# Gathering tiles of a graph layer in halves of eight: one landing count, a spread middle stage, and setup chunks in another order

### What is the reference?

```python
def reference(x, src, dst, ...):
    h = jnp.maximum(_layernorm(x), 0.0)
    # layer 0
    seg_sum = segment_sum(h[src], dst)
    counts = segment_sum(ones, dst)
    h_neigh = seg_sum / maximum(counts, 1.0)[:, None]
    x = x + concatenate((h, h_neigh), 1) @ W_left + b_left + h @ W_right
    # layer 1
    h = jnp.maximum(_layernorm(x), 0.0)
    h_raw = h @ W.T + b
    g = h_raw / maximum(norm(h_raw), 1e-12) * (sigmoid(h @ mag_w.T + mag_b) * 1.5)
    scores = g[src] @ a_s + g[dst] @ a_t
    ex = exp(scores - segment_max(scores, dst)[dst])
    agg = segment_sum(g[src] * (ex / (segment_sum(ex, dst)[dst] + 1e-10))[:, None], dst)
    return x + clip_norm(expmap0(g + agg), 0.95)
```

### What does the change do?

A slot of 16 tiles becomes two halves of 8. The gathers of a half are put on a semaphore of their own (`s_rows[h]`), all but the fifth, which goes on the one count `s_mark`; before that fifth gather GpSimd waits until all of the half before has landed, so that a mark tells that every tile ahead of its half is there. `freed_at` has an entry for each half, and GpSimd waits for TensorE once for each half. TensorE waits on `s_mark` alone, at the start of a group for the tiles up to visit 8, and ahead of visit 9 for the rest. A register load of which nothing is used stands ahead of the gather that carries the mark. On VectorE the middle steps move: the bias from visit 4 to 2, the statistics from visit 8 to 9, the scale from 9 to 10, the shift from 10 to 12. In setup the chunks stand between other steps, and a chunk's shifts are computed inside the statistics of the next one; their small tiles live in the space of `acc`.

```diff
+    HG = TG // 2
+    MARK = 4
     FRONT = GROUPS * TG - TILES
     LAST_VISITS = VISITS - (GROUPS - 1) * GV
     VC = -(-VISITS // P)
     VP = VC * P
     SLOTS = 4
     PLACES = SLOTS * TG
-    FIRST_LANDED = 16 * (TG - FRONT)
+    HALVES = 2 * GROUPS
+    CHECK = 8
...
             def statistics(c):
                 dve.wait_ge(s_xl[c % XB], (c // XB + 1) * 16)
                 for j in range(CK):
+                    if c and j == 3:
+                        shifts_of(c - 1)
                     norm.step(nc.vector.bn_stats(bn6[(c * CK + j) % 2][:, :], xbuf[c % XB][:, j, :]))
                     nc.vector.memset(junk[:, 0:1], 0.0)
                     nc.vector.bn_aggr(stat[c % 2][:, j, :], bn6[(c * CK + j) % 2][:, :]).then_inc(s_st, 1)
@@ -541,8 +547,6 @@
 
             def chunk(c):
                 statistics(c)
-                if c:
-                    shifts_of(c - 1)
...
-                own.step(nc.vector.scalar_tensor_tensor(col(29), pidx[0:NB, :], -float(P), col(28), ALU.mult, ALU.add))
-                own.step(nc.vector.tensor_scalar(upto_lim[0:NB, :], iota[0:NB, 0:NB], float(TG * P), float((TG - FRONT) * P),
-                                                 ALU.mult, ALU.add))
+                own.mark(nc.vector.scalar_tensor_tensor(col(29), pidx[0:NB, :], -float(P), col(28), ALU.mult, ALU.add))
+                for h in range(2):
+                    at = slice(h * NB, (h + 1) * NB)
+                    own.mark(nc.vector.tensor_scalar(upto_row[0:1, at], iota[0:1, 0:NB], float(TG),
+                                                     float((h + 1) * HG - 1 - FRONT), ALU.mult, ALU.add))
+                    own.mark(nc.vector.tensor_scalar(upto_lim[0:NB, at], iota[0:NB, 0:NB], float(TG * P),
+                                                     float(((h + 1) * HG - FRONT) * P), ALU.mult, ALU.add))
+                own.wait()
                 own.step(nc.vector.tensor_scalar(upto[0:NB, :], upto_lim[0:NB, :], col(29), None, ALU.is_gt))
...
+                own.step(nc.vector.tensor_scalar(vplace_i, vpos, float(1 + FRONT), None, ALU.add))
+                own.mark(nc.vector.tensor_scalar(vslot_i, vplace_i, PLACES - 1, None, ALU.bitwise_and))
+                own.mark(nc.vector.tensor_scalar(vrest_i, vplace_i, HG - 1, None, ALU.bitwise_and))
+                own.step(nc.vector.tensor_copy(vplace, vplace_i))
+                own.mark(nc.vector.tensor_copy(vslot, vslot_i))
                 own.step(nc.vector.tensor_copy(vrest, vrest_i))
-                own.mark(nc.vector.tensor_scalar(voff[:, 1, :], vrest[:, 0, :], float(RW), None, ALU.mult))
+                own.mark(nc.vector.tensor_scalar(voff[:, 1, :], vslot, float(RW), None, ALU.mult))
                 own.step(nc.vector.tensor_tensor(vplace, vplace, vrest, ALU.subtract))
-
-
-                count = 16.0 * TG / PLACES
-                own.mark(nc.vector.tensor_scalar(vplace[:, 0, :], vplace[:, 0, :], count, -16.0 * FRONT, ALU.mult, ALU.add))
-                own.step(nc.vector.tensor_scalar(vplace[:, 1:SLOTS, :], vplace[:, 1:SLOTS, :], count, None, ALU.mult))
-                own.step(nc.vector.tensor_scalar(voff[:, 2, :], vplace[:, 0, :], float(FIRST_LANDED), None, ALU.max))
-                nc.vector.tensor_scalar(voff[:, 3:2 + SLOTS, :], vplace[:, 1:SLOTS, :], float(16 * TG), None, ALU.max)\
-                    .then_inc(s_to_pe, 1)
+                nc.vector.tensor_scalar(voff[:, 2, :], vplace, 16.0 / HG, 16.0, ALU.mult, ALU.add).then_inc(s_to_pe, 1)
...
             rows_ahead()
             search_row()
             chunk(0)
+            chunk(1)
             block_ends()
             ranks()
+            chunk(2)
             visit_steps()
+            chunk(3)
             visit_rows()
             tile_places()
+            chunk(4)
             bias_products()
-            chunk(1)
             layer_weights()
             offsets()
             tile_matches()
-            for c in range(2, 5):
-                chunk(c)
-            senders()
-            sender_columns()
             chunk(5)
             chunk(6)
+            senders()
+            chunk(7)
+            sender_columns()
+            chunk(8)
             receivers()
+            chunk(9)
             receiver_columns()
-            chunk(7)
             run_links()
+            chunk(10)
             run_tables()
-            for c in range(8, CHUNKS):
+            for c in range(11, CHUNKS):
                 chunk(c)
             shifts_of(CHUNKS - 1)
...
-        def tile_gathers(pool, table, width, s_idx, s_rows, s_done):
-
-            def group(k, first):
-                for i in range(first, TG):
-                    at = (k * TG + i) * RW
-                    pool.indirect_dma_start(ring[:, at:at + width], None, table,
-                                            bass.IndirectOffsetOnAxis(idx_st[k][:, i:i + 1], 0)).then_inc(s_rows[k], 16)
+        def landed(h, g):
+
+            return g * ((HG - 1) * 16) - (16 * (FRONT - 1) if h == 0 else 0)
+
+        def tile_gathers(pool, table, width, s_idx, s_rows, s_mark, s_done):
+
+            def gather(k, i, signal):
+                at = (k * TG + i) * RW
+                pool.indirect_dma_start(ring[:, at:at + width], None, table,
+                                        bass.IndirectOffsetOnAxis(idx_st[k][:, i:i + 1], 0)).then_inc(signal, 16)
+
+            def all_ahead(g, h):
+
+                pool.wait_ge(s_rows[1 - h], landed(1 - h, g + h))
+                if not isinstance(g, int) or 2 * g + h > 1:
+                    pool.wait_ge(s_mark, g * 32 + (h - 1) * 16)
 
             def turn(r, k, g):
                 pool.wait_ge(s_idx[k], r * 16 + 16)
-                freed = pool.value_load(freed_at[0:1, bass.ds(g - SLOTS, 1)], min_val=1, max_val=VISITS)
-                pool.wait_ge(s_blocks, 2)
-                pool.wait_ge(s_done, freed)
-                group(k, 0)
+                for h in range(2):
+                    freed = pool.value_load(freed_at[0:1, bass.ds(h * BLOCKS + g - SLOTS, 1)], min_val=1, max_val=VISITS)
+                    pool.wait_ge(s_blocks, 2)
+                    pool.wait_ge(s_done, freed)
+                    for i in range(h * HG, h * HG + MARK):
+                        gather(k, i, s_rows[h])
+                    all_ahead(g, h)
+
+                    pool.value_load(freed_at[0:1, bass.ds(g + (36 if h == 0 else 45), 1)], min_val=1, max_val=VISITS)
+                    gather(k, h * HG + MARK, s_mark)
+                    for i in range(h * HG + MARK + 1, h * HG + HG):
+                        gather(k, i, s_rows[h])
 
             for k in range(SLOTS):
                 pool.wait_ge(s_idx[k], 16)
-                group(k, FRONT if k == 0 else 0)
+                for h in range(2):
+                    for i in range(FRONT if k == 0 and h == 0 else 0, HG):
+                        if i == MARK and k + h > 0:
+                            all_ahead(k, h)
+                        gather(k, h * HG + i, s_mark if i == MARK and k + h > 0 else s_rows[h])
             with pool.Fori(1, FULL) as r:
...
         def sp_gather0(sp):
-            def landed(r, k):
-
-                return r * (TG * 16) - (FRONT * 16 if k == 0 else 0)
-
             def indices(r, k, g, first=0):
 
                 if isinstance(r, int) and r == 0:
                     pass
                 else:
-                    sp.wait_ge(s_rows0[k], landed(r, k))
+                    for h in range(2):
+                        sp.wait_ge(s_rows0[h], landed(h, g - SLOTS + 1))
+                    sp.wait_ge(s_mark0, g * 32 - (2 * SLOTS - 1) * 16)
                 sp.dma_start(idx_st[k][:, first:TG], tile_src[:, bass.ds(g * TG + first, TG - first)]).then_inc(s_idx0[k], 16)
...
-                with nc.allow_non_contiguous_dma("one column"):
-                    sp.dma_start(need_st[k][:, :], visit_off[2:2 + SLOTS, bass.ds(g * GV + (n - 1), 1)]
-                                 .rearrange("q o -> o q")).then_inc(s_meta0[k], 16)
+                with nc.allow_non_contiguous_dma("two columns"):
+                    sp.dma_start(need_st[k][:, :], visit_off[2:3, bass.ds(g * GV + CHECK, 2, n - 1 - CHECK)])\
+                        .then_inc(s_meta0[k], 16)
...
                 if isinstance(g, int) and g == 0:
                     pe.wait_ge(s_meta0[0], METAS0 * 16)
 
-                if isinstance(g, int) and g < SLOTS - 1:
-                    at = tile_place(pe, k, 0)
-                    for q in range(g + 2):
-                        pe.wait_ge(s_rows0[q], FIRST_LANDED if q == 0 else 16 * TG)
-                else:
-                    landed = [pe.value_load(need_st[k][0:1, q:q + 1], min_val=FIRST_LANDED, max_val=16 * TG * (FULL + 1))
-                              for q in range(SLOTS)]
-                    at = tile_place(pe, k, 0)
-                    for q in range(SLOTS):
-                        pe.wait_ge(s_rows0[q], landed[q])
+                ending = isinstance(g, int) and g == GROUPS - 1
```

(71 more changed lines are left out.)

### What did one profiled run look like?

The page is one execution under the profiler, slowest core; times in us unless marked ns, Lnnn a source line. Parts: engine busy times, 40 slices in busy tenths (PEclk is TensorE's granted clock), DMA queues, the critical chain, the costliest instruction groups (busy, mean ns, idle before and its releaser), DMA issues. The chain is left out here.

```text
span 4541.9 us, 74042 instructions
## 1 busy us (share of the span) xinstructions
PE 3013.0 (66%) x9634; PEld 2029.3 (45%) x9634; DVE 2549.2 (56%) x8930; ACT 1818.9 (40%) x5295; POOL 3181.5 (70%) x3361
## 2 busy tenths in 40 slices
PE   2277777777777777776746776776776777766740
PEld 2155545545555554554524444444444444444420
DVE  7566656656666665666534544444554554444558
ACT  3111111111111211111236666666665666666656
POOL 2577776776777777777267777777777777777755
PEclk8677777778777777777767777777778777787775
DMA  6544444444444444444234444444444444444439
GB/s 210 181 133 130 128 126 116 124 126 115 126 129 124 125 129 123 124 125 131 66 100 110 109 109 109 109 109 110 109 109 109 109 109 109 108 109 110 109 112 271
DMA packets 351632, 559.50 MB, mean 123 GB/s; under 512 B 149603, under 2 KB 243739, under 8 KB 351287
## 3 DMA queue, kind: packets, MB, share of 16 engines
q0 software_dynamic: 158736, 426.27, 34.7%
q1 hardware_dynamic: 129799, 64.11, 5.5%
q10 hardware_dynamic: 62784, 66.45, 4.4%
HBM read 499.90 MB, written 58.25 MB: 123 GB/s over the span
## 5 line engine op out<-in xcount | busy, mean ns | idle before, releaser
L873 POOL DMA_INDIRECT ring<-table,idx_st x1660 | 1570.8, 946 | 590.1 <-issue 590.1
L893 POOL DMA_INDIRECT ring<-table,idx_st x1563 | 1482.9, 949 | 645.3 <-issue 470.9
L1431 PE MATMUL bank<-ring,onehot 128*128 128x257 f32 x3320 | 1313.8, 534 | 188.0 <-ACT onehot L1487 187.0
L1595 DVE SCALAR_TENSOR_TENSOR acc<-acc,fcol,bank 128x257 f32 x1660 | 800.0, 482 | 557.7 <-PE bank L1431 452.0
L1235 DVE TENSOR_TENSOR acc<-acc,bank 128x257 f32 x1660 | 700.8, 422 | 620.0 <-PE bank L1146 507.4
L1487 ACT ACTIVATE onehot<-work,wcol,nwcol 128x128 f32<-128x128 f32 x1660 | 801.7, 483 | 548.7 <-DVE acc L1595 528.6
L1431 PEld LDWEIGHTS bank<-ring,onehot 128*128 128x128 f32 x3320 | 763.0, 256 | 518.0 <-ACT onehot L1487 329.2
L1146 PE MATMUL bank<-ring,onehot 128*128 x1760 | 669.8, 514 | 403.4 <-DMA ring<-table,idx_st 236.4
L1146 PE MATMUL bank<-ring,extra 128*128 x1560 | 543.6, 459 | 183.2 <-DVE onehot L1243 104.0
L1146 PEld LDWEIGHTS bank<-ring,onehot 128*128 128x128 f32 x1760 | 399.8, 249 | 580.1 <-issue 538.8
L1480 ACT ACTIVATE work<-iota,loc_st 128x128 f32<-128x128 f32 x1660 | 634.2, 388 | 15.0 <-ACT nwcol L1471 0.2
(11 more groups left out here) (284 smaller groups left out, 2584.5 us busy)
## 6 DMA issues: line engine op xcount, KB each, us to landing
ring<-table,idx_st POOLq DMA_INDIRECT x3223
table<-work ACTq DMA_DIRECT2D x98, 129.0 KB
ring<-in_x SPq DMA_DIRECT2D x14, 896.0 KB, 6.7
table<-ring ACTq DMA_DIRECT2D x14, 896.0 KB, 5.2
mid<-work ACTq DMA_DIRECT2D x98, 128.0 KB
ring<-table SPq DMA_DIRECT2D x14, 896.0 KB, 9.6
ring<-mid SPq DMA_DIRECT2D x14, 896.0 KB, 7.5
work<-table ACTq DMA_DIRECT2D x97, 128.0 KB
```

The costliest lines, as they stand in the source:

```text
L873: pool.indirect_dma_start(rows[:, k, i * RW:i * RW + width], None, table, bass.IndirectOffsetOnAxis(idx_st[k][:, i:i + 1], 0)).then_inc(s_ ...
L893: pool.indirect_dma_start(ring[:, at:at + width], None, table, bass.IndirectOffsetOnAxis(idx_st[k][:, i:i + 1], 0)).then_inc(s_rows[k], 16)
L1431: nc.tensor.matmul(psum[VB[(k + i) % VIS]][:, 0:ACW], onehot[(k + i) % 4][:, :], rows[:, k, i * RW:i * RW + ACW], start=True, stop=True).t ...
L1595: nc.vector.scalar_tensor_tensor(at, at, fcol[u][:, i:i + 1], psum[VB[(k + i) % VIS]][:, 0:ACW], ALU.mult, ALU.add).then_inc(s_acc1, 1)
```

### How long did it take before?

| | before |
|---|---|
| time, median of 3 runs | 4535.51 us (4534.19 to 4542.61) |
| profiled execution, its own time | 4543.65 us |
| its span | 4541.9 us |
| mean granted clock of TensorE | 0.756 |
| GpSimd busy | 3181.5 us (70%) |
| TensorE matmul busy | 3013.0 us (66%) |
| VectorE busy | 2549.2 us (56%) |
| ScalarE busy | 1818.9 us (40%) |
| tile gathers of the first stage, first and last start | 141.6 and 2196.8 us |
| first gather of the second stage | 2282.49 us |

### Did it help?

New time over old: 0.9688, so faster.

The changed kernel takes 4397.47 us (4396.67 to 4399.27, four runs), against 4539.06 us for the kernel before in the same comparison. The ratio is 0.9688, with a 95% interval of 0.9671 to 0.9705: about 141 us less. The span of the profiled execution fell from 4541.9 to 4397.5 us, by 144.4 us, and the mean granted clock of TensorE went from 0.756 to 0.778.

A forecast was written before the change was run, and what follows sets the result against it. The prediction took GpSimd to bound the first gather stage. From 4535 us it took 65 for waits on TensorE and 10 for setup, and added 5 for register loads and met waits: 4465 us, range 4425 to 4550.

The forecast's parts named there:

- GpSimd is nearest to its limit; both sides wait for each other because 16 tiles are told and freed at once: First gather stage: GpSimd bounds it at 1.316 us per gather; whole slots of 16 make GpSimd and TensorE wait on each other.
- the 85 us of GpSimd's waits: First gather stage: 102.4 us in 57 waits for TensorE to free a slot, less the ordinary 0.30 us each.
- TensorE's 236 us of waits for tiles: First gather stage: TensorE waits 236.4 us in 91 waits for the gathers.
- About 65 us of the 85 go: First gather stage: halves of eight tiles remove most of GpSimd's lost waiting for TensorE, saving about 65 us.
- The second stage starts 85 us after the last gather either way: Between the stages: the 85 us interval stays the same, so the saving in the gathers counts in full.
- Register loads and met waits on GpSimd cost little, 5 us: GpSimd's slot ends in stage one: added register loads and already met waits cost 5 us.
- The 147 us feared: Strongest opposing case: three added GpSimd instructions per slot cost 0.5 us each, giving about 4588 us; slower by over 0.2%: 0.19.
- Setup brings 10 us: Setup: chunks set into VectorE's waits bring the last store, and so the first gather, forward by about 10 us.

### Why was the prediction wrong?

**The main cause.** The change made the kernel faster mostly because TensorE loads one landed count at the start of each group of 17 visits (and one more ahead of visit 9), and not four in a row. With three register loads put back there and all else left, the kernel took 4505.6 us instead of 4397.5, 108 us of the 141. With the freeing by halves, the wait for half a group's tiles, the middle steps and the order of setup undone and the one count kept, it took 4425.5 us against 4542.3, a gain of 117 us. Before, from the fourth group on, TensorE stood idle for at least 2.0 us at every start, in the median 2.36 us. A group that waited for no tile then took 20.0 us, against GpSimd's 19.94 us for its tiles. Once in a loop turn of four groups, VectorE's idle time of some 6 us came on top, so that a turn took 85.6 us where GpSimd needs 80.0. Over the 21 turns that have it this makes 5.6 x 21 = 118 us, an estimate that lies near both gains. TensorE, and not GpSimd, set the pace. Now an undisturbed group takes 17.3 us, which makes room for those 6 us; a turn takes 80.7 us, and GpSimd's pace is what is left.

**"GpSimd is nearest to its limit; both sides wait for each other because 16 tiles are told and freed at once": the step that failed.** The prediction took the 85 us of GpSimd's waits and TensorE's 236 us of waits for tiles as the price of a coarse handshake. In fact GpSimd's waits were the sign of a slower partner: a turn of four groups took TensorE 85.6 us, and GpSimd needs 80.0. With slots of 16 freed at once again the kernel took 4396.4 us, no change; with the whole group's tiles awaited at its start it took 4407.2 us, 10 us more. With the three loads put back and the halves kept, the kernel was 35 us faster than before, and some 15 of these are setup's. Of TensorE's 236 us of waits put down to landing tiles, most was probably the register loads. The timeline shows idle times of 2.17 and 2.41 us at a group's start 20 us and more after the last gather too; at 2.2 us in each of the 91 waits the loads would make up 200 us of the 236, by an estimate that no run checks. The removal of three loads in TensorE's stream did not enter the sum at all.

**"About 65 us of the 85 go": right in direction by luck, and too small.** The halves, which were to save it, were worth 10 us beside the one count, at the end of the stage and not in the gathers; all of the 85 went with the loads. The stretch from first to last gather became 96.3 us shorter, to 1.254 us per gather, the engine's own pace of 1.25.

**"The second stage starts 85 us after the last gather either way": wrong, by 34 us.** This interval fell from 85.7 to 51.5 us. It holds a fixed end of some 31 us, from the last add on, and before that the visits by which TensorE lags: 55.2 us before, 20.1 after. With the loads put back the lag was 61.5 us. With the one count kept and the rest undone it was 30.3 us (last gather at 2099.6, last add at 2129.9), so that some 25 of the 35 us come from the loads; the wait for half a group's tiles is worth another 9, as with the whole group's tiles awaited the lag was 28.9 us. A partner that is the slower one is far behind at the end, and the whole lag is on the path.

**"Register loads and met waits on GpSimd cost little, 5 us": held.** The 147 us feared for three more of them in each slot did not come. The issue time is 452.2 / 1484 = 0.305 us per gather, 0.313 before. The same kind of instruction costs much on TensorE at a group's start, where idle time shows it, and nothing that these rows show on GpSimd; why is not shown.

**"Setup brings 10 us": right, a little small.** The first gather started 14.4 us earlier. With the old order of setup put back the kernel took 4414.3 us, 15 us more, and the last gather was as much later as the first.

**The range.** Its low end was 4425 us. Of the 144.4 us by which the profiled execution became shorter, 14.4 are setup and 65 were forecast for the gathers. The other 65 us are the rest of GpSimd's excess and the shorter lag, and the sum had nothing for either: the pace of TensorE was missing from it.

### What carries over to other kernels?

Before a wait between two engines is put down to the size of the handshake, compare the pace of each side alone: take a stretch in which it waits for nobody, such as the one after the producer's last transfer, and set the time of one round beside the other's. Then do the same for a whole turn of the loop, since an idle time that comes once a turn, here some 6 us of VectorE, adds to the consumer's pace. If the consumer needs as long as the producer or longer, every instruction in its stream that is not hidden counts. Here register loads in a row at the start of a round were such instructions, and merging several counts into one was worth more than finer halves. The consumer's lag at the end of a stage belongs to the path too, and it shrank when the consumer gained a margin.

### What did the runs show of the hardware?

Three more register loads in TensorE's stream raised the idle time at a group's start from 0.16 and 0.21 us in two starts to 2.21 and 2.73 us in two others, and from 0.64 to 2.60 us in the median of 95. By an estimate from these numbers one load takes 0.65 to 0.86 us. The Trainium skill, page DMA: Bandwidth & Descriptors, section Latency and other measured facts, gives about 600 ns as the floor of a `tensor_load`; if that stands for the load of one register here, the measured price agrees in size and lies a little above it.

VectorE stood idle for 5.5 to 6.9 us at the first group of each loop turn but the first, in the kernel before and in the changed one alike. The profile names nothing that ended it.

The three loads also lowered TensorE's granted clock: its mean over the kernel was 0.778 to 0.790 in the four runs of the changed kernel and 0.755 to 0.759 in the four with the loads put back. These are busy times, instruction counts, granted clock, DMA share and GB/s of the first gather stage: the changed kernel, then the one with the three loads put back.

```profile
127.00:2107.00 1980.00, 1465.94 (x5042) 997.88 (x5042) 1290.09 (x4852) 382.96 (x1143) 1481.76 (x1563) 0.81 0.47 132
```

```profile
126.00:2212.00 2086.00, 1495.45 (x5042) 1063.52 (x5042) 1295.77 (x4849) 388.16 (x1143) 1483.53 (x1563) 0.76 0.45 125
```

The same 5042 matmul records kept TensorE busy for 1465.94 us at a granted clock of 0.81 and for 1495.45 us at 0.76, 29.5 us or 2% more. So the slower clock is worth at most about 30 of the 108 us, by an estimate that puts all of it on the path; the rest is the idle time and what it delays. No run separates the two.
